# A transformer block on one core: feed-forward units paired on the partitions, tokens along them

**Trace summary.** How to read it: one execution, slowest core, us unless ns; L and a number is a source line. 1 busy time by engine, 2 the same in 40 slices (tenths; PEclk the granted TensorE clock), 3 DMA queues, 4 the chain that set the end, 5 groups by cost and what they waited for, 6 DMA issues and landing times.

```text
span 706.7 us, 22356 instructions
## 1 busy us (share of the span) xinstructions
PE 645.5 (91%) x8080; PEld 451.9 (64%) x8080; DVE 628.9 (89%) x1437; ACT 565.2 (80%) x1107; POOL 480.6 (68%) x521
## 2 busy tenths in 40 slices
PE   3378899999999999999999999999999999999794
PEld 1135566667667677667777677667677667667562
DVE  5677799999999999899999999999999999889852
ACT  3238699779988798879988799789988899779870
POOL 3003588757977498766977498767977498667982
PEclk9669899999999999999999999999999999999997
DMA  8431323323333243324333343324333243324100
GB/s 242 92 90 46 80 59 92 83 68 94 91 90 75 65 106 92 74 71 100 91 88 71 72 106 91 92 54 99 91 92 77 63 104 93 80 65 99 47 2 16
DMA packets 67598, 58.34 MB, mean 83 GB/s; under 512 B 8608, under 2 KB 67104, under 8 KB 67488
## 3 DMA queue, kind: packets, MB, share of 16 engines
q1 hardware_dynamic: 67488, 56.91, 33.6%
HBM read 4.32 MB, written 2.10 MB: 9 GB/s over the span
## 4 chain that ended last, share of the span: by engine, by line
PE 49%; DVE 22%; issue 11%; SPq 8%; DMA 5%; POOL 3%; ACT 2%; POOLq 0%; ACTq 0%; DVEq 0%
PE job L743 15%; PE score L743 12%; PE approx L743 9%; PE y L743 9%; DMA stack<-qk 5%; DVE p_lo L664 4%; PE job L781 3%; DVE mx L642 3%; DVE qk L613 2%; DVE mx L648 2%; SPq L325 2%; DVE yT L616 2%; SPq L324 2%; DVE mx L644 2%; DVE y L673 1%
## 5 line engine op out<-in xcount | busy, mean ns | idle before, releaser
L394 POOL TENSOR_TENSOR p_lo<-p,p_hi 128x512 f16<-128x512 f32 x192 | 231.8, 1214 | 72.8 <-ACT p_hi L490 72.7
L483 ACT ACTIVATE p<-score 128x512 f32<-128x512 f32 x320 | 190.4, 595 | 74.2 <-PE score L743 68.3
L743 PE MATMUL score<-stack 128*128 128x512 f16 (+7 forms) x1024 | 224.1, 303 | 0.5 <-ACT p L483 0.4
L490 ACT ACTIVATE p_hi<-p 128x512 f16<-128x512 f32 x320 | 201.0, 629 | 1.2
L401 POOL TENSOR_TENSOR y_lo<-y,y_hi 128x512 f16<-128x512 f32 x64 | 84.5, 1320 | 105.9 <-ACT y_hi L498 105.6
L743 PE MATMUL approx<-stack 128*128 128x512 f16 (+3 forms) x512 | 135.9, 307 | 20.1 <-DMA stack<-qk 17.6
L743 PE MATMUL y<-v_hi,p_hi 128*128 128x65 f16 x1280 | 150.8, 195 | 1.9 <-POOL p_lo L394 0.8
L743 PE MATMUL y<-v_lo,p_hi 128*128 128x64 f16 x1280 | 150.7, 194 | 0.0
L743 PE MATMUL y<-v_hi,p_lo 128*128 128x65 f16 x1280 | 150.4, 194 | 0.0
L743 PEld LDWEIGHTS y<-v_hi,p_hi 128*128 128x128 f16 x1280 | 120.2, 98 | 17.0 <-issue 3.7
L664 DVE TENSOR_TENSOR p_lo<-p,p_hi 128x512 f16<-128x512 f32 x128 | 117.5, 918 | 5.0 <-ACT p_hi L490 5.0
(11 more groups left out here) (85 smaller groups left out, 1247.9 us busy)
## 6 DMA issues: line engine op xcount, KB each, us to landing
stack<-qk SPq DMA_DIRECT2D x384, 128.0 KB, 2.5
xs<-x_dram SPq DMA_DIRECT2D x8, 256.0 KB, 5.6
out_dram<-res SPq DMA_DIRECT2D x8, 256.0 KB, 2.6
stack<-mrow SPq DMA_DIRECT2D x64, 2.0 KB
w_raw<-wqT_dram SPq DMA_DIRECT2D x1, 512.0 KB, 4.0
w_raw<-wkT_dram SPq DMA_DIRECT2D x1, 512.0 KB, 6.0
w_raw<-wvT_dram SPq DMA_DIRECT2D x1, 512.0 KB, 6.9
w_raw<-wo_dram SPq DMA_DIRECT2D x1, 512.0 KB, 8.3
```

What stands on the lines that cost most here:

```text
L394: pool.tensor_tensor(p_lo[:, p % 2, s], p32[:, p % 2, s], p_hi[:, p % 2, s], ALU.subtract).then_inc(p_lo_pool, 1)
L483: nc.scalar.activation(p32[:, p % 2, c * 512:(c + 1) * 512], score_bank[(CH * p + c) % 2][:, :], ACT.Exp, scale=SCALE).then_inc(exp_done, 1)
L490: nc.scalar.activation(p_hi[:, p % 2, c * 512:(c + 1) * 512], p32[:, p % 2, c * 512:(c + 1) * 512], ACT.Copy).then_inc(p_hi_done, 1)
L743: return nc.tensor.matmul(o, l, r, start=start, stop=stop)
```

**Starting point.**

| what | before |
|---|---|
| median of 3 runs | 703.59 us (703.05 to 705.15) |
| the profiled execution's own time, its span | 708.57 us, 706.7 us |
| TensorE matmuls busy | 645.5 us (91%), 8080 instructions |
| TensorE weight loads busy | 451.9 us (64%) |
| VectorE busy | 628.9 us (89%), 1437 instructions |
| ScalarE busy | 565.2 us (80%), 1107 instructions |
| GpSimd busy | 480.6 us (68%), 521 instructions |
| chain that ended last, by engine | PE 49%; DVE 22%; issue 11%; SPq 8%; DMA 5%; POOL 3%; ACT 2% |

**Task.**

```python
xn = layernorm(x)                                  # x: [8, 512, 128]
q, k, v = (einsum('ntc,hdc->nhtd', xn, w) for w in (w_q, w_k, w_v))
a = softmax(causal(q @ k.T / sqrt(64)))
attn = (a @ v).reshape(n, t, 1024) @ w_o
s = xn @ Win + bin_                                # [8, 512, 64]
h = relu(s[..., None] * W1 + b1)                   # W1, b1: [64, 16]
g = einsum('btmh,mh->btm', h, W2) + b2             # W2: [64, 16]
return x + attn + g @ Wout + bout
```

**Change tried.** The two halves of the partitions now hold different units instead of different tokens: unit u lies on partitions 0 to 63 and unit u + 8 on 64 to 127, and all 512 tokens lie along each partition. The 16 steps of 256 columns become 8 steps of 512 columns, with new places in the slots. Win is loaded twice side by side, so that its product gives both halves at once; Wout stands twice one above the other, so that the output product adds the halves; b2 is set to zero in the lower half.

```diff
@@ -39,7 +39,7 @@
     MSC = 32.0
     LIFT = 8.0 * float(np.log(64.0))
     BIG = -1.0e30
-    HALF = T // 2
+    UNITS = INNER // 2
 
 
     def col(h, j):
@@ -80,7 +80,7 @@
 
 
     def ffn_at(slot, place):
-        spots = [(1, 3), (1, 4)] + [(s, c) for s in range(2, PAIRS) for c in ((2, 3, 4) if s < 4 else (3, 4))]
+        spots = [(s, 4) for s in range(1, PAIRS - 1)] + [(PAIRS - 1, 2), (PAIRS - 1, 4)]
         return [u for u, spot in enumerate(spots) if spot == (slot, place)]
 
     PROLOGUE = [("X", 0), ("Q", 0), ("K", 0), ("Q", 1), ("K", 1), ("Q", 2), ("K", 2), ("Q", 3), ("K", 3),
@@ -162,16 +162,16 @@
         w_raw = sb("w_raw", [P, 4, HD], f32)
         w_hi = sb("w_hi", [P, 4, HD], f16)
         w_lo = sb("w_lo", [P, 4, HD], f16)
-        win_raw = sb("win_raw", [P, M], f32)
-        win_hi = sb("win_hi", [P, M], f16)
-        win_lo = sb("win_lo", [P, M], f16)
+        win_raw = sb("win_raw", [P, 2, M], f32)
+        win_hi = sb("win_hi", [P, 2, M], f16)
+        win_lo = sb("win_lo", [P, 2, M], f16)
         wout_raw = sb("wout_raw", [P, C], f32)
-        wout = sb("wout", [P, 2, C], f32)
+        wout = sb("wout", [P, C], f32)
         bout = sb("bout", [P, 1], f32)
         bin_ = sb("bin", [P, 1], f32)
-        w1s = sb("w1s", [P, INNER], f32)
-        b1s = sb("b1s", [P, INNER], f32)
-        w2s = sb("w2s", [P, INNER], f32)
+        w1s = sb("w1s", [P, UNITS], f32)
+        b1s = sb("b1s", [P, UNITS], f32)
+        w2s = sb("w2s", [P, UNITS], f32)
         b2s = sb("b2s", [P, 1], f32)
 
         id32 = sb("id32", [P, P], f32)
@@ -210,10 +210,10 @@
         y_hi = sb("y_hi", [P, 2, TT, P], f16)
         y_lo = sb("y_lo", [P, 2, TT, P], f16)
         yT = sb("yT", [P, PAIRS, 2, T], f16)
-        fs = sb("fs", [P, HALF], f32)
-        ft = sb("ft", [P, HALF], f32)
-        fr = sb("fr", [P, 2, HALF], f32)
-        fg = sb("fg", [P, HALF], f32)
+        fs = sb("fs", [P, T], f32)
+        ft = sb("ft", [P, T], f32)
+        fr = sb("fr", [P, 2, T], f32)
+        fg = sb("fg", [P, T], f32)
         oT = sb("oT", [P, T], f32)
         res = sb("res", [P, TT, C], f32)
 
@@ -261,7 +261,7 @@
         pool_on = sem("pool_on")
         sp_on = sem("sp_on")
         out_in = sem("out_in")
-        FFN_STEPS = 2 * INNER - 1
+        FFN_STEPS = 2 * UNITS - 1
         relu_done = sem("relu_done")
 
         block = ctx.enter_context(nc.Block())
@@ -303,11 +303,11 @@
             for n in range(1, NB):
                 load_x(n)
 
-            loads = [(win_raw[:, :], w_in), (bout[:, :], b_out.rearrange("(m o) -> m o", o=1))]
+            loads = [(bout[:, :], b_out.rearrange("(m o) -> m o", o=1)), (b2s[0:M, :], b2.rearrange("(m o) -> m o", o=1))]
             for half in range(2):
-                r = slice(half * M, (half + 1) * M)
-                loads += [(wout_raw[r, :], w_out), (w1s[r, :], w1), (b1s[r, :], b1), (w2s[r, :], w2),
-                          (bin_[r, :], b_in.rearrange("(m o) -> m o", o=1)), (b2s[r, :], b2.rearrange("(m o) -> m o", o=1))]
+                r, u = slice(half * M, (half + 1) * M), slice(half * UNITS, (half + 1) * UNITS)
+                loads += [(win_raw[:, half, :], w_in), (wout_raw[r, :], w_out), (w1s[r, :], w1[:, u]), (b1s[r, :], b1[:, u]),
+                          (w2s[r, :], w2[:, u]), (bin_[r, :], b_in.rearrange("(m o) -> m o", o=1))]
             for to, source in loads:
                 sp.dma_start(to, source).then_inc(w_in_ffn, 16)
 
@@ -382,7 +382,8 @@
                                pattern=[[1, P]], channel_multiplier=-1).then_inc(consts, 1)
 
             pool.memset(v_hi[:, :, :, :, D:VW], 1.0).then_inc(consts, 1)
-            pool.memset(wout[:, :, :], 0.0).then_inc(consts, 1)
+            pool.wait_ge(consts, 11)
+            pool.memset(b2s[M:P, :], 0.0).then_inc(consts, 1)
             pool.wait_ge(consts, 12)
             pool.memset(stack[D:D + 1, :, K_MX, :, :], MSC).then_inc(consts, 1)
 
@@ -403,7 +404,7 @@
 
             def ffn(n, u):
                 k = FFN_STEPS * n + 2 * u - 1
-                pool.wait_ge(relu_done, INNER * n + u + 1)
+                pool.wait_ge(relu_done, UNITS * n + u + 1)
                 pool.sem_inc(pool_on, 1)
                 if u == 0:
                     pool.tensor_scalar(fg[:, :], fr[:, 0, :], w2s[:, 0:1], b2s[:, 0:1], ALU.mult, ALU.add).then_inc(ffn_step, 1)
@@ -515,11 +516,8 @@
 
                         weights_high((2, 3), w_in_vo, 32)
                         act.wait_ge(w_in_ffn, 16 * 14)
-                        nc.scalar.activation(win_hi[:, :], win_raw[:, :], ACT.Copy, scale=WS).then_inc(w_hi_done, 1)
-                        act.wait_ge(consts, 12)
-                        for half in range(2):
-                            r = slice(half * M, (half + 1) * M)
-                            nc.scalar.activation(wout[r, half, :], wout_raw[r, :], ACT.Copy, scale=WS).then_inc(w_hi_done, 1)
+                        nc.scalar.activation(win_hi[:, :, :], win_raw[:, :, :], ACT.Copy, scale=WS).then_inc(w_hi_done, 1)
+                        nc.scalar.activation(wout[:, :], wout_raw[:, :], ACT.Copy, scale=WS).then_inc(w_hi_done, 1)
                     if job[:2] == ("K", 3):
                         root(TT, NB * TT, stat_steps(TT))
                     if job[:2] == ("V", 1):
@@ -618,7 +616,7 @@
 
                     if positive(n):
                         dve.wait_ge(ffn_step, FFN_STEPS * n)
-                    V.tensor_scalar(fs[:, :], src[:, 0:HALF], 1 / WS, bin_[:, 0:1], ALU.mult, ALU.add).then_inc(job_read, 1)
+                    V.tensor_scalar(fs[:, :], src[:, :], 1 / WS, bin_[:, 0:1], ALU.mult, ALU.add).then_inc(job_read, 1)
                 elif kind == "O" and which:
 
                     dve.wait_ge(job_read, before)
@@ -687,7 +685,7 @@
                     if job[:2] == ("K", 2):
                         weights_low((2, 3))
                         dve.wait_ge(w_hi_done, 5)
-                        V.scalar_tensor_tensor(win_lo[:, :], win_raw[:, :], WS, win_hi[:, :], ALU.mult, ALU.subtract).then_inc(w_lo_done, 1)
+                        V.scalar_tensor_tensor(win_lo[:, :, :], win_raw[:, :, :], WS, win_hi[:, :, :], ALU.mult, ALU.subtract).then_inc(w_lo_done, 1)
                     if job[:2] in APPROX_READ:
                         p = APPROX_READ.index(job[:2])
                         for c in range(CH):
@@ -768,9 +766,8 @@
                         t = slice((2 * half + j) * P, (2 * half + j + 1) * P)
                         last = three(dst[:, j * 256:(j + 1) * 256], xT_hi[:, t], xT_lo[:, t], w_hi[:, 2, s], w_lo[:, 2, s], True, True)
                 elif kind == "F":
-                    for half in range(2):
-                        t = slice(half * HALF, (half + 1) * HALF)
-                        last = three(dst[half * M:(half + 1) * M, 0:HALF], win_hi[:, :], win_lo[:, :], xT_hi[:, t], xT_lo[:, t], True, True)
+                    last = three(dst[:, :], win_hi[:, :, :].rearrange("p a m -> p (a m)"), win_lo[:, :, :].rearrange("p a m -> p (a m)"),
+                                 xT_hi[:, :], xT_lo[:, :], True, True)
                 elif kind == "Y":
                     g = PAIRS * n + which
                     pe.wait_ge(y_lo_done, g + 1)
@@ -790,9 +787,8 @@
                                      p == pairs[0], which >= 0 and p == pairs[-1])
                     if which < 0:
                         pe.wait_ge(ffn_step, FFN_STEPS * n)
-                        pe.wait_ge(w_hi_done, 7)
-                        for half in range(2):
-                            last = mm(dst[:, half * HALF:(half + 1) * HALF], wout[:, half, :], fg[:, :], False, half == 1)
+                        pe.wait_ge(w_hi_done, 6)
+                        last = mm(dst[:, :], wout[:, :], fg[:, :], False, True)
                 elif kind == "R":
                     pe.wait_ge(job_read, o_read)
                     for i in range(TT):
```

**Forecast.** The prediction took TensorE to set the pace, busy 78.99 of 80.00 us mid-kernel; minus 3.5 us of its waits and plus about 1 us at the end gave minus 2.5, so 701.1 us, range 697.0 to 705.5 us.

**Effect.** New time over old: 1.0099, so slower.

The changed kernel took 711.23 us (median of 4 runs, 709.73 to 711.33), the kernel before 703.86 us (median of 4 runs, 703.05 to 705.15): ratio 1.0099, 95% interval 1.0081 to 1.0117. The forecast was 701.1 us with a range up to 705.5.

A forecast was written before the change was run, and what follows sets the result against it.

The forecast's parts named there:

- TensorE sets the pace, and the change takes almost nothing of its work.: Middle of the kernel: TensorE busy 78.99 of 80.00 us; same columns streamed, input product in three instructions instead of six.
- Fixed cost falls: about 50 us on GpSimd, 25 on ScalarE, VectorE pays 2 more.: Feed-forward units: GpSimd 161 to 112 us, ScalarE relus 76 to 51 us, VectorE's wider input read about 2 us more.
- A lighter GpSimd leaves VectorE's subtractions less disturbed, and a third of 10.4 us of TensorE's waits comes back.: TensorE's waits between 100 and 660 us (v_lo 5.2, stacking transfers 4.3, y_lo 0.9): minus 3.5 us, ScalarE also lighter.
- At the end, two wide units ahead of the last y_lo cost about 1 us.: End of GpSimd's order: two wider units before the last y_lo, each some 0.6 us longer, plus about 1 us.
- The way to a slower kernel: a longer step holds up the p_lo or exponential that follows on its own engine, about 708 us.: Slot's last place, GpSimd 2.0 and ScalarE 0.8 us: 0.05 us in 64 slots plus 1 us; slower by over 0.3%: 0.17.

**Why the prediction was wrong.**

The main cause: VectorE, almost as full as TensorE, is held up by GpSimd, and the change moved GpSimd's steps so that VectorE comes second in more of the meetings. Above all, VectorE's subtraction p_lo of place 1 (the second of a slot's five places) came second to GpSimd's subtraction y_lo in 34 of 64 slots, where it had been 16. VectorE's 128 subtractions p_lo went from 117.5 to 146.3 us (918 to 1143 ns each), VectorE as a whole became 14.4 us busier, and TensorE waited 20.8 instead of 5.2 us for VectorE's v_lo. That this sets the time was shown by exchanging two items of VectorE's order, so that p_lo of place 1 starts ahead of y_lo in most slots: the changed kernel then took 693.1 us and the kernel before, with the same exchange, 694.5 us, where without it they took 711.2 and 703.9.

The exchange also takes away the meetings of this p_lo with GpSimd's own p_lo, so its whole gain is not y_lo's. But those fell about alike in both kernels, from 13.7 to 0.4 us in the old and from 12.4 to none in the new one, so they do not explain that the gap closed. What y_lo cost this p_lo fell from 28.9 to 15.5 us in the new kernel and rose from 8.9 to 11.3 in the old one. The meetings at place 0 with the wide multiply stayed (17 us over the undisturbed time), and the loss went all the same. One reserve: with the exchange TensorE was busy 79.6 of 80 us in both and set the pace, which can hide a cost left on VectorE. Over six sequences at full clock the gap between new and old units fell from 11.4 to 3.4 us (one execution each), not to none.

Point by point:

- *TensorE sets the pace, and the change takes almost nothing of its work.* The second half held. The first holds only while VectorE keeps up: after the change TensorE was busy 76.45 of 80 us and waited for VectorE. VectorE was busy 77.13 of 80 us before, a figure that stood in the same row as TensorE's 78.99, and the prediction did not read it as a second limit.
- *Fixed cost falls: about 50 us on GpSimd, 25 on ScalarE, VectorE pays 2 more.* ScalarE went from 76.3 to 51.3 us for the relus and VectorE's input read from 3.8 to 5.9 us, as said. GpSimd's steps fell by 39 us, not 50: the wide multiply took 749 ns, as estimated, but the wide add 1423 ns where 1.2 us had been estimated (1261 ns at the shortest; VectorE holds GpSimd up as well). At equal places the wide form is worth having: 16 narrow units put pairwise at the new places took 730.0 us, 8 wide ones 711.2.
- *A lighter GpSimd leaves VectorE's subtractions less disturbed, and a third of 10.4 us of TensorE's waits comes back.* This is the step that failed, in sign; for the third, the prediction had given no reason. The 10.4 us became 23.1: 20.8 for v_lo and 2.3 for the stacking transfers. GpSimd was busy 39 us less, and yet VectorE's p_lo took 28.8 us more: the amount of GpSimd's work did not decide it, but which of the two engines started first. In the middle of the changed kernel y_lo began 0.06 to 0.10 us before VectorE's p_lo in five of a sequence's eight slots, and p_lo lasted some 1.63 us there instead of 0.68. In the kernel before the order of the two varied more from slot to slot.
- *At the end, two wide units ahead of the last y_lo cost about 1 us.* As far as that wait goes it fits: TensorE's longest wait for y_lo, at the end, grew from 3.2 to 4.2 us.
- *The way to a slower kernel: a longer step holds up the p_lo or exponential that follows on its own engine, about 708 us.* The side was right, the mechanism was not: the hold-up is on VectorE, across engines. TensorE's matmuls waited 0.8 us for GpSimd's p_lo before and 0.3 after.

The trace shows that a meeting is no sharing: whichever starts second does nearly all of its work once the other is done. A p_lo of 0.68 us begun 0.08 us after y_lo ended 0.55 us after it, and the scaling of the maxima, 8 columns and 0.17 us when alone, took 1.25 us when GpSimd's add of 1.27 us had begun 0.04 us ahead of it (in the run with the relu a place earlier). The Trainium skill says the same in "SBUF — State Buffer", section "Who interferes with whom": VectorE and GpSimd have a port pair in common, a VectorE instruction in one of its two-port modes, or with two SBUF inputs against a GpSimd instruction that reads SBUF, contends for it, and "Issue order, not op shape, decides who blocks." This case's traces agree, with the numbers just given; in which mode the scaling of the maxima ran, no row shows. Read together with VectorE's 77.13 of 80 us, the rule is a warning that moving GpSimd's steps is a move on VectorE's path.

My first explanation for the loss fell in part. It said that the multiply, starting when its relu lands at place 4 (the last of a slot), delays VectorE and so brings the meeting with y_lo. Leaving out multiply and add did bring the kernel to 692.6 us and the meetings lost to y_lo from 34 to 8. But moving the relu a place earlier gave 716.4 us and moving the whole unit a place earlier 718.4 us: the steps then met the scaling of the maxima, which rose from 11.3 to 30.7 and 35.2 us. Why y_lo comes to stand just ahead of p_lo in so many slots was not isolated.

**What to carry to other kernels.**

Where VectorE runs near full beside a busy GpSimd (77 and 60 of 80 us here), read the timeline of the two side by side, not their busy sums: list the VectorE instructions that grow when GpSimd runs, and see which of the pair starts first. Fewer or shorter instructions on GpSimd can make VectorE slower if they shift that order; what helped here was an exchange of two items in VectorE's order, worth 9 us in the old and 18 us in the new kernel. And when the busiest engine is at 79 of 80 us, look whether a second one stands at 77: it is the next limit.

**What the runs showed of the hardware that was not expected.**

- A VectorE instruction on 8 columns was among the dearest victims: the scaling of the row maxima, mx, took 171 ns at the least and up to 1091 ns in the kernel before, where it cost 26.7 us in 64 instructions.
- Instructions of VectorE that read the matmul results did not grow: the low part of the queries and keys, qk, took 681 ns before and 686 after, that of the values, v_lo, 414 and 411.
- ScalarE's relu took 596 ns for 256 columns and 803 for 512; GpSimd's add had a shortest time of 722 ns for 256 and 1261 for 512. Doubling the columns cost 35% more on the one and 75% on the other.
